# QR factor and sign pivots by panels of 16 columns in PSUM, in a four-block transformer kernel

## What was changed

The reduction works on panels of 16 columns. VectorE holds a panel in PSUM, on all 128 partitions: the panel's 16 own rows spread to every partition, and behind them each partition's own row. A step is a reciprocal, a scaled row, an outer product and a subtraction there, with no product on TensorE. Between two panels TensorE turns the finished columns, VectorE keeps them, TensorE updates the next panel, VectorE masks its diagonal block and TensorE spreads it. The Gram matrix stands on partitions 64 to 127 beside an identity, so that 4 panels invert the triangle. The pivots are done likewise, with two halves of 64 partitions for the two triangles.

Panels 0 to 2 of the reduction stand on the start and on beats 0 to 63 of attention 0. Panel 3, the fixes (four now) and the pivots stand on the experts' products, 0.72 of a place for each step. The second unread product of beats 46 to 63 is gone; the first one, ahead of each score product, stays. The products that make the row maxima run less far ahead of the scores, and some small loads move.

```diff
-FIX_AT = (54, 56, 58, 60, 62)
+PB = 16
+PANELS = D // PB
+D_AT, OWN_AT, PRODUCT_AT = 0, PB * PB, PB * PB + PB
+STEP_SLOTS = 0.72
-R_BEAT = 10
+R_BEAT = 12
-DENSE_FROM = 46
...
+    steps("qr", 0, 0, *[("pre", 0)] * 2, *[("start", i) for i in range(4)], *[("bounce", 0)] * 6, *[beat(b) for b in (4, 6, 8, 10)])
+    hand_on("qr", 0, beat(11), beat(12), beat(14))
+    steps("qr", 1, 0, *[beat(15 + 23 * i // PB) for i in range(PB)])
+    hand_on("qr", 1, beat(39), beat(40), beat(42))
+    steps("qr", 2, 0, *[beat(43 + 20 * i // PB) for i in range(PB)])
+    hand_on("qr", 2, beat(63), ("tail", 0), ("tail", 1))
...
+    steps("qr", 3, 0, *[later(STEP_SLOTS) for _ in range(PB)])
+    for i in range(FIXES):
+        at[0] = int(at[0]) + 1
+        put(later(0), "fix", i + 1)
+    put(later(1), "mask", "lu", 0)
+    put(later(0), "spread", "lu", 0)
+    for k in range(PANELS):
+        steps("lu", k, 0, *[later(STEP_SLOTS) for _ in range(PB)])
+        if k < PANELS - 1:
+            at[0] = int(at[0]) + 1
+            hand_on("lu", k, later(1), later(1), later(0))
...
-    ahead, lead = per - 1, per + per // 2
+    ahead, lead = per - 1, per + per // 4
-    return min(per * NG, ahead + 1 + beat + min(3 * (beat + 1) // 4, lead - ahead))
+    return min(per * NG, ahead + 1 + beat + min((beat + 1) // 2, lead - ahead))
...
-                    if l == 0 and beat >= DENSE_FROM:
-                        product_for_nobody(beat)
...
+            def turn_panel(what, k):        # TensorE
+                pe.wait_ge(*on("panel_done", (what, k)))
+                columns = slice(0, (k + 1) * PB)
+                if what == "qr":
+                    nc.tensor.transpose(factor[columns, 0:D], inverted[D:P, columns], eye[D:P, D:P])
+                    done = nc.tensor.transpose(factor[columns, D:3 * D], scaled[:, columns], eye)
+                else:
+                    done = nc.tensor.transpose(factor[columns, 0:P], scaled[:, columns], eye)
+                done.then_inc(*sig("panel_turned", (what, k)))
...
+            def step(what, k, s):           # VectorE
...
+                if what == "lu":
+                    y, p = panel[:, s, s:s + 1], pivots[:, k * PB + s:k * PB + s + 1]
+                    lin_step(v.tensor_scalar(p, y, -0.5, y, ALU.is_ge, ALU.add))
+                    if not (last and k == PANELS - 1):
+                        lin_step(v.reciprocal(at, p))
+                elif not (last and k == PANELS - 1):
+                    lin_step(v.reciprocal(at, panel[:, s, s:s + 1]))
+                if not last:
+                    rows, columns = PB - s, PB - 1 - s
+                    product = masked[:, 0:rows * columns].rearrange("p (r c) -> p r c", c=columns)
+                    rest, row, column = panel[:, s + 1:PB + 1, s + 1:PB], panel[:, s, s + 1:PB], panel[:, s + 1:PB + 1, s]
+                    if what == "lu":
+                        lin_step(v.tensor_scalar(weights[:, 0:columns], row, at, None, ALU.mult))
+                    else:
+                        lin_step(v.scalar_tensor_tensor(out=weights[:, 0:columns], in0=at.to_broadcast([P, columns]), scalar=1e37, in1=row,
+                                                        op0=ALU.min, op1=ALU.mult))
+                    lin_step(v.tensor_tensor(product, weights[:, 0:columns].unsqueeze(1).to_broadcast([P, rows, columns]),
+                                             column.unsqueeze(2).to_broadcast([P, rows, columns]), ALU.mult))
+                    lin_step(v.tensor_tensor(rest, rest, product, ALU.subtract))
+                    return
...
+            def keep_rows(what, k):         # VectorE
+                dve.wait_ge(*on("panel_turned", (what, k)))
+                rows, width = slice(0, (k + 1) * PB), 3 * D if what == "qr" else P
+                step_seen(v.tensor_copy(rows_kept[rows, 0:width], factor[rows, 0:width]), "panel_rows_kept", (what, k))
```

More of the change, by code:

```diff
@@ L92, in put, with steps, hand_on, beat @@
         slots.setdefault(slot, []).append(item)
-    places = [("pre", 1), ("pre", 2)] + [("start", i) for i in range(4)] + [("bounce", 0)] * 4 + [("max", 2 * i + 1) for i in range(7)]
-    left = D - 1 - len(places)
-    places += [("beat", 0, 53 * i // left) for i in range(left)]
-    put(("pre", 0), "gram", 0)
[L98 to L101, removed]
+    def steps(what, k, first, *places):
+        for i, place in enumerate(places):
+            put(place, "step", what, k, first + i)
+    def hand_on(what, k, turned, updated, spread):
+        put(turned, "turn_panel", what, k)
+        put(turned, "keep_rows", what, k)
+        put(updated, "update", what, k)
+        put(updated, "mask", what, k + 1)
+        put(spread, "spread", what, k + 1)
+    def beat(b):
+        return "beat", 0, b
+    put(("pre", 0), "gram", 0)
+    put(("pre", 0), "mask", "qr", 0)
+    put(("pre", 0), "spread", "qr", 0)
+    steps("qr", 0, 0, *[("pre", 0)] * 2, *[("start", i) for i in range(4)], *[("bounce", 0)] * 6, *[beat(b) for b in (4, 6, 8, 10)])
[4 more added lines that the diff above has]
+    hand_on("qr", 2, beat(63), ("tail", 0), ("tail", 1))
     hidden_places = []
@@ L105, in side_work, with later @@
         hidden_places += [("fc1", e, m) for m in range(MH)]
[L106 to L109, removed]
+        hidden_places += [("fc2", e, t, k) for t in range(TB if e < E - 1 else 2) for k in range(3)]
+    hidden_places.pop()
+    at = [0.0]
+    def later(slots):
+        place = hidden_places[int(at[0])]
+        at[0] += slots
+        return place
+    steps("qr", 3, 0, *[later(STEP_SLOTS) for _ in range(PB)])
[9 more added lines that the diff above has]
+            hand_on("lu", k, later(1), later(1), later(0))
+    for k in range(TURNS):
+        put(later(1), "turn", k)
     for h in range(2):
@@ L183, in host_constants @@
     pick = (np.arange(P)[:, None] == HP * np.arange(G)[None] + HD).astype(np.float32)
-    first = np.concatenate([np.eye(P, dtype=np.float32), pick, before], 1)
+    twice = np.tile(np.eye(D, dtype=np.float32), (2, 1))
+    first = np.concatenate([np.eye(P, dtype=np.float32), pick, before, twice], 1)
     f = np.arange(FOLD)
@@ L193, in host_constants @@
         fold[0:len(m), i * D:(i + 1) * D] = m
-    sign = np.where(r % 2, -1.0, 1.0)
-    limit = np.where(r[:, None] > r[None], 1e37 * sign[None], 0.0)
     above = (r[None] > r[:, None]).astype(np.float32)
-    schur = np.concatenate([np.diag(sign), limit, above], 1).astype(np.float32)
-    return {"c_first": first, "c_small": small, "c_fold": fold, "c_schur": schur}
+    return {"c_first": first, "c_small": small, "c_fold": fold, "c_above": above}
 class Book:
@@ L244, in build @@
         h_low = sb("h_low", [P, 2, N], F32R)
-        first = sb("first", [P, P + G + E * E])
+        first = sb("first", [P, P + G + E * E + D])
         eye, pick, before = first[:, 0:P], first[:, P:P + G], first[:, P + G:P + G + E * E]
+        twice = first[:, P + G + E * E:P + G + E * E + D]
         ones = sb("ones", [16, P])
@@ L273, in build @@
         b1 = sb("b1", [P, E + 2, MH])
+        with ExitStack() as scope:
+            unreduced = sb("unreduced", [P, D], F32, scope)
+            scaled = sb("scaled", [P, D], F32, scope)
+            masked = sb("masked", [P, PB * PB], F32, scope)
+            rows_kept = sb("rows_kept", [D, 3 * D], F32, scope)
         b2 = sb("b2", [P, 2, C])
@@ L287, in build @@
         table_junk = sb("table_junk", [P, 2 * len(LAYERS)])
-        consts = sb("consts", [P, 2 * NH + 2])
+        consts = sb("consts", [P, 2 * NH + 3])
         minus_half, eps_col, half = consts[:, 0:2 * NH], consts[:, 2 * NH:2 * NH + 1], consts[:, 2 * NH + 1:2 * NH + 2]
+        one = consts[:, 2 * NH + 2:2 * NH + 3]
         mx = [sb(f"mx{i}", [P, TB * G]) for i in range(2)]
@@ L297, in build @@
         v_c = heads_small[0:CH, 0:NC3, :, :].rearrange("p i t h -> p i (t h)")
-        schur = sb("schur", [D, 2 * D])
-        schur_tables = sb("schur_tables", [D, 2 * D])
+        inverted = sb("inverted", [P, D])
+        inverse = sb("inverse", [P, PB])
+        weights = sb("weights", [P, PB])
+        work = sb("work", [D, D])
+        above_diagonal = sb("above_diagonal", [D, D])
         p_turned = h_full[0:D, 1, 0:C]
         basis = sb("basis", [D, C])
-        W, pivots = schur[:, 0:D], schur[:, D:2 * D]
+        pivots = inverted
         hh = sb("hh", [D, 4])
@@ L653, in schur_row @@
[L653 to L661, removed]
+                    {"gram": gram_product, "mask": lambda what, k: None, "spread": spread, "step": lambda what, k, s: None,
+                     "turn_panel": turn_panel, "keep_rows": lambda what, k: None, "update": update, "fix": fixing_product,
+                     "turn": rotation_turned, "skew": skew_product, "fold": fold_product, "norm": norm_moved, "series": series_product,
+                     "square": square_product, "mods": lambda pair: mods(*pair)}[item[0]](*item[1:])
@@ new lines, in _ @@
+            factor = ps[:, HH_BANK, :]
```

(122 more changed lines are left out.)

80 lines of the change are left out of this document (23 added, 57 removed).

## The program it belongs to

```python
def rotation(x, cond, P, W, b):         # P is 288 x 64
    U, _ = jnp.linalg.qr(P)             # signs of its columns as LAPACK gives them
    R = expm(skew(silu(cond) @ W.T + b))          # 64 x 64
    z = jnp.einsum('btn,nd->btd', x, U)
    return x + jnp.einsum('btd,nd->btn', jnp.einsum('btd,bde->bte', z, R) - z, U)
x = block0(x, cond)      # attention of 16 heads of 18, then 4 experts of 288 -> 1152 -> 288
x = rotation(x, cond, P, W, b)
x = block2(x, cond)
x = block3(x, cond)
```

## The kernel as it stood

| | |
|---|---|
| time, median of 3 | 689.46 us (687.35 to 690.84) |
| the profiled execution | 689.79 us, span 688.0 us on the slowest core |
| TensorE busy | 575.9 us (84%) |
| VectorE busy | 394.2 us (57%) |
| ScalarE, GpSimd busy | 271.3 us, 181.5 us |
| chain that ended last | PE 51%, DVE 25%, DMA 8%, ACT 7%, issue 6% |
| VectorE, 200 to 360 us: L1727, L1730, L1731, L1732, 59 pivots | 12.6 + 9.2 + 14.9 + 14.4 = 51.1 us |

### One profiled run, no edit

How to read it: one execution, slowest core, us unless ns; L and a number is a source line. 1 busy time by engine, 2 the same in 40 slices (tenths; PEclk the granted TensorE clock), 3 DMA queues, 4 the chain that set the end, 5 groups by cost and what they waited for, 6 DMA issues and landing times.

```text
span 688.0 us, 9379 instructions; the slowest of 8 cores (672.4 to 688.0 us)
## 1 busy us (share of the span) xinstructions
PE 575.9 (84%) x3208; PEld 392.8 (57%) x3208; DVE 394.2 (57%) x1091; ACT 271.3 (39%) x431; POOL 181.5 (26%) x175
## 2 busy tenths in 40 slices
PE   4768489889998999899998895378999998667887
PEld 2445243445665677687776774254444687454467
DVE  5578556664435555767658647569661534557431
ACT  6401134333425434606326222204686370415733
POOL 2400033200013352634616314001331161203513
PEclk9968869998999999999999999579999999969999
DMA  7670851100312020331702300456220430452100
GB/s 186 163 199 7 163 121 43 48 24 23 110 33 88 0 79 1 98 118 35 217 1 72 95 12 8 125 169 133 71 62 19 124 95 12 127 149 62 44 1 19
DMA packets 28749, 54.28 MB, mean 79 GB/s; under 512 B 3578, under 2 KB 15262, under 8 KB 28702
## 3 DMA queue, kind: packets, MB, share of 16 engines
q1 hardware_dynamic: 27676, 51.97, 28.1%
q10 hardware_dynamic: 1026, 1.71, 0.9%
HBM read 45.47 MB, written 7.37 MB: 77 GB/s over the span
## 4 chain that ended last, share of the span: by engine, by line
PE 51%; DVE 25%; DMA 8%; ACT 7%; issue 6%; SPq 2%; DVEq 1%; POOL 0%; ACTq 0%
PE ps L591 6%; DVE mx L1501 4%; PE ps L571 4%; PE ps L478 4%; PE ps L538 3%; PE ps L479 3%; PE ps L480 3%; PE ps L622 3%; PE ps L850 3%; PE ps L852 2%; PE ps L851 2%; PE ps L564 2%; DMA qT<-xhat 2%; DMA kT<-parts 2%; DMA stage<-in_L_w 2%
## 5 line engine op out<-in xcount | busy, mean ns | idle before, releaser
L1501 DVE TENSOR_REDUCE mx<-ps 128x1 f32<-128x512 f32 x160 | 103.8, 686 | 50.2 <-PE ps L538 42.0
L1334 ACT ACTIVATE pT<-ps 128x512 f32<-128x512 f32 x160 | 90.4, 597 | 104.2 <-PE ps L571 98.9
L1159 POOL TENSOR_TENSOR w_l<-stage,w_h 128x1152 fp32r<-128x1152 f32 (+1 forms) x21 | 49.9, 2380 | 201.5 <-ACT w_h L1277 201.5
L1165 POOL TENSOR_TENSOR hid_l<-hid,hid_h 128x512 fp32r<-128x512 f32 (+1 forms) x54 | 66.6, 1234 | 111.7 <-ACT hid_h L1372 111.0
L538 PE MATMUL ps<-kT,qT 128*128 128x512 f32 x160 | 69.6, 467 | 24.6 <-DMA kT<-parts 22.2
L571 PE MATMUL ps<-qT,kT 128*128 128x512 f32 (+1 forms) x192 | 67.3, 392 | 5.2 <-DMA qT<-xhat 4.3
L850 PE MATMUL ps<-w_h,hid_h 128*128 128x288 f32 x198 | 64.0, 323 | 2.2 <-DVE w_l L1472 2.2
L1370 ACT ACTIVATE hid<-ps,b 128x512 f32<-128x512 f32 (+1 forms) x54 | 35.1, 649 | 71.7 <-PE ps L482 71.7
L852 PE MATMUL ps<-w_h,hid_l 128*128 128x288 f32 x198 | 59.4, 300 | 0.0
L851 PE MATMUL ps<-w_l,hid_h 128*128 128x288 f32 x198 | 59.4, 300 | 0.0
L591 PE MATMUL ps<-pT,vals 128*32 128x512 f32 (+1 forms) x384 | 56.4, 562 | 1.9 <-ACT pT L1334 1.5
(11 more groups left out here) (256 smaller groups left out, 1062.6 us busy)
## 6 DMA issues: line engine op xcount, KB each, us to landing
stage<-in_L_w SPq DMA_DIRECT2D x24, 576.0 KB, 4.4
mod_columns<-in_mod_columns SPq DMA_DIRECT2D x6, 864.0 KB, 8.3
kT<-parts SPq DMA_DIRECT2D x12, 288.0 KB
stage<-in_L_w_qkv SPq DMA_DIRECT2D x6, 432.0 KB, 3.6
stage<-in_L_w SPq DMA_DIRECT2D x6, 432.0 KB, 4.8
qT<-parts SPq DMA_DIRECT2D x8, 288.0 KB
stage<-in_w_skew SPq DMA_DIRECT2D x6, 384.0 KB, 4.0
mod_gate<-in_mod_gate SPq DMA_DIRECT2D x6, 324.0 KB, 10.1
```

The costliest lines, as they stand in the source:

```text
L1165: gp.tensor_tensor(hid_l[:, m, 0:n], hid[m % 3][:, 0:n], hid_h[:, m, 0:n].bitcast(F32), ALU.subtract).then_inc(*sig("hidden_low", (l, e, m)))
L1334: run(pT[:, step % 2, j * N:(j + 1) * N], bank, ACT.Exp, scale=SCALE).then_inc(*read(l, "S", beat))
L1501: v.tensor_reduce(mx[g % 2][:, t * G + j:t * G + j + 1], bank, AX_X, ALU.max).then_inc(*read(l, "M", k))
```

## Forecast, written ahead of the run

The prediction took TensorE as nearly full in the first attention and fuller in the experts, which turn VectorE-bound. Sum: 689.5 - 17 (attention) - 3 (experts) + 2 (hand-overs), about 671.5 us; forecast 672, range 654 to 690.

## Measured

New time over old: 1.0514, so slower.

The changed kernel takes 724.75 us (723.8 to 729.76) against 688.47 us of the kernel before in the same runs: a ratio of 1.0514, with a 95% interval of 1.048 to 1.0548. It is 36 us slower.

A forecast was written before the change was run, and what follows sets the result against it.

The forecast's parts named there:

- the row products of the elimination leave TensorE: First attention: 13.3 us busy and 9.3 us of waiting leave TensorE; with the filler 32.6 us, of which 17 taken.
- The second unread product costs 10 us of TensorE: First attention, last 18 beats: the dense filler, two halves of 5.0 us each, goes from TensorE.
- VectorE's load in the experts: Experts: 49.5 + 64 x 1.1 + 16 x 0.9 + 10, about 145 us busy and 155 with gaps.
- The rest of VectorE's work, 49.5 us in the sum: Experts: VectorE's 49.5 us, to which pivots, QR steps, hand-overs and fixes were added.
- The 10 us for the gaps between its operations: Experts: VectorE about 145 us busy and 155 with gaps, as long as the stage.
- So it turns from TensorE-bound to VectorE-bound and I take only 3 us: Experts: TensorE loses 19.4 us of pivot rows and 5.1 of waits, but VectorE fills the stage; gain 3 us.
- The way to the other side: Experts: VectorE's queue delays weight splits and expert sums, stage 158 to some 175 us, total 697; chance of slower 0.11.
- Hand-overs between panels: Each three trips between the engines; some 2 us cost in the attention.

## Looking back

### Why the prediction was wrong

The forecast was 672 us, 17 us faster than before; the kernel took 724.75 us, against 688.47. The main cause is VectorE's queue in the experts: with the three rank-1 operations of each pivot step left out and all of TensorE's work kept, the experts fell from 197.1 to 161.2 us and the kernel from 724.37 to 685.6 us. Second comes the schedule of the row maxima in attentions 1 and 2: with it put back alone the kernel took 706.3 us. With both edits it took 666.42 us.

- **Attention 0: the row products of the elimination leave TensorE. Right, and too small.** 17 us were taken; the stage went from 128.6 to 103.7 us. On core 0 of the kernel before, the row products had 15.8 us of busy time and 12.2 us of waiting in that stage, as much as the gain and a little more. That the gain is theirs is argued from these rows: no run put the products back. The shorter lead and the later turn of the maxima hold in this stage too, and TensorE waits there for the division of the heads, 6.5 us on core 7; what they cost in attention 0 stays open.
- **The second unread product costs 10 us of TensorE. Wrong.** Put back alone, it lengthened attention 0 by 1 to 2 us. In the changed kernel TensorE is busy for only 83.0 of 103.7 us there, so it may stand where TensorE would wait; what it cost in the fuller queue of the kernel before was not measured.
- **VectorE's load in the experts. Right, in part by errors that cancel.** 145 us were forecast and 145.0 measured; a pivot step was to take 1.1 us and took 1,120 ns. The rest of VectorE's work, 49.5 us in the sum, was 3 us too high, because the 51.1 us taken off for the old pivots are 59 of the 64; but the splits of the weights then took 18.7 us instead of 14.8, and a few other small operations grew too. The 10 us for the gaps between its operations were too few: in 198.0 us VectorE was idle 53.0, 26 of them in gaps under 0.8 us. Busy time and short gaps alone are 171 us, above the 157 of the stage before.
- **"So it turns from TensorE-bound to VectorE-bound and I take only 3 us": this step failed.** It took the stage to be as long as the fuller of two queues. But both run in order and hand work to each other all along: the terms of the matrix exponential, the weight splits, the expert sums, the fixes and the panels. Where TensorE came first it waited for what stood in VectorE's queue behind pivots and QR steps. It was idle for 40.1 us against 8.6 before, 36 of them in waits for VectorE, 9.9 us of it for one weight split; and VectorE was idle for 27 us in gaps over 0.8 us. TensorE's granted clock fell from 0.98 to 0.84 over the stage, and its busy time grew from 148.9 to 157.9 us although it lost 19.4 us of products. So 31.5 us more of idle time and 9 us more of busy time made 197 us of 157. With the pivot steps made light the idle time was 13.3 us and the busy time 147.7. Before, the row product of every pivot tied the two queues together, at a cost of 19.4 us of products and 4.7 us of waits; whether the loss of this tie did harm is not shown. With light pivots and no tie the stage takes 161.2 us.
- **The way to the other side was named, and priced too low.** It had the weight splits delayed behind pivots, the experts at 175 us and the kernel at 697. The mechanism is the one measured, the stage 22 us longer still, and VectorE's queue was 73% full there, not over 95%.
- **Hand-overs between panels: small, as said.** Without those of the pivots the experts take 188.9 us instead of 197.1.
- **The maxima of the later attentions: missed altogether.** The diff shortens their lead over the scores and turns them later in every attention, though only attention 0 changed its work. Attention 2 went from 39.0 to 52.4 us and attention 1 from 63.0 to 72.8, of which some 5 are a lower granted clock in that profile. With the old lead alone attention 2 is back at 43.3 us; with the old turn as well attention 1 is at 63.2 on the cores at full clock and attention 2 at 39.7. The sum had no term for it.

The stages close the sum: -3.3 -24.9 +1.0 +40.1 +9.8 +0.3 +13.4 -0.5 = +35.9 us, against 36.3 measured.

The price of a pivot step shows why small panels saved VectorE nothing. It has five operations where the kernel before had four, and most of each is a fixed part. The one-element test takes 221 ns. The outer product takes 404 ns for 240 elements and 156 for 2:

```profile
L1805 DVE TENSOR_TENSOR masked<-weights,ps 128x240 f32<-128x240 f32 x5 | 2.0, 404 | 0.2
...
L1805 DVE TENSOR_TENSOR masked<-weights,ps 128x2 f32<-128x2 f32 x5 | 0.8, 156 | 0.2
```

That is 1.04 ns for each element more. Over a panel it has 91 elements on average (1,360 in 15 steps) and takes 249 ns. The Trainium skill, "VectorE: DVE Perf Modes", section "The TRN2 errata", has a fixed part too in its row for VectorE: 120 cycles of a clock of 0.96 GHz for an operation from PSUM to SBUF, and a cycle for each element at the plain rate. By that row one element takes 126 ns, an estimate. The trace agrees on the slope and shows a larger fixed part, the 221 ns of the test.

### What to carry to other kernels

When a serial chain is moved from a pair of engines to one, price the stage by the points at which the two queues meet, not by the longer of their busy times: for an engine that was 73% busy TensorE waited 36 us in this stage, because what it needed stood behind the chain in that engine's queue. Small operations chained one to one cost mostly their number: an outer product of 91 elements on average took 249 ns, and one of 2 elements still 156. And when a diff changes a constant that several stages share, price every stage that reads it.

### What the runs showed of the hardware that was not expected

A granted clock between the two levels of 1.2 and 2.4 GHz: all eight cores of the changed kernel ran at 0.81 of 2.4 GHz through attention 1. Rows of core 7 in it and just ahead of it (columns: the stretch and its length in us, busy us and instructions of PE, PEld, DVE, ACT and POOL, the granted clock, the DMA share and GB/s):

```profile
464.00:470.80 6.80, 6.16 (x33) 4.72 (x31) 5.86 (x13) 0.59 (x1) 0.00 (x0) 0.81 0.59 156
470.80:477.60 6.80, 5.84 (x21) 3.63 (x22) 6.46 (x13) 3.47 (x7) 0.00 (x0) 0.81 0.01 3
...
518.40:525.20 6.80, 6.80 (x35) 4.48 (x32) 4.16 (x8) 4.53 (x9) 2.55 (x2) 0.81 0.23 65
```

In the profile of the kernel before no core shows that value. What it costs can be read where one profile has both: with light pivots and the old schedule of the maxima, attention 1 took 69.6 us on cores 4 and 5, which had 0.81 through it, and 62.8 to 63.2 us on the five cores that had 1.00. The Trainium skill, "TensorE: Matmul & The Clock Gate", section "Seeing it yourself", tells of a peak-current limiter that takes a whole die to 13/16 of 2.4 GHz, which is 0.8125. The value agrees; that it takes a whole die does not. In these profiles cores have it in pairs, 0 and 1, 2 and 3, 4 and 5, 6 and 7: in the run just told cores 4 and 5 had it and cores 6 and 7 of the same die never, and without the hand-overs of the pivots cores 6 and 7 had it through attention 1 and cores 4 and 5 never. Why the changed kernel meets it and the one before does not stays open.

One weight split of 128x144 elements took 2.65 us on VectorE, where the shortest of its line took 0.307. It began 0.13 us after a GpSimd operation of 2.61 us, which split other weights, and ended 0.17 us after it:

```profile
321.57 2.61 POOL L1224 TENSOR_TENSOR w_l<-stage,w_h 128x1152 fp32r<-128x1152 f32 x1
321.70 2.65 DVE L1542 TENSOR_TENSOR w_l<-stage,w_h 128x144 fp32r<-128x144 f32 x1
```

The Trainium skill, "SBUF — State Buffer", section "SBUF: two separate sides", says that a VectorE operation with two inputs from SBUF and a GpSimd operation that reads SBUF take turns at one pair of ports, each for a whole instruction. The trace agrees in this one instance. In the experts that line took 18.7 us in all, against 14.8 before, so for this line it is at most 4 of the 40 us; some 2 of them lie within the longest wait of TensorE, 9.9 us.
